# Graph attention layer on one core: two passes over halves of i, half-row gathers, ranks moved up, sorting by one-hot matmuls

## Chip, cores and metric

The kernel runs on one core of a Trainium2 chip. The metric is the device time of one execution in microseconds, as a median of several. The engines are TensorE (PE), VectorE (DVE), ScalarE (ACT), GpSimd (POOL) and SyncE (SP), whose queue issues most DMAs.

## What is computed

```python
h = maximum(layernorm(x), 0)                 # x: 2048 x 128
XW = h @ W                                   # 128 x 128 weights
s_col = XW @ a[0, :128]; s_row = XW @ a[0, 128:]
den = exp(leaky_relu(s_row[:, None] + s_col[None, :], 0.01))   # 2048 x 2048
num = A @ den                                # A: 2048 x 2048, under 1% nonzero, dense f32
att = where(num != 0, den / num, 0)
out = x + A @ (att @ XW)
```

## The kernel before

**The idea.** The exponential of the leaky sum is a maximum of two products, one of exp(s_row) and exp(s_col) and one of their hundredths. After division by a factor of column j it is max(gp[k] * w[j], p[k]). The kernel sorts the columns j by c = s_col and cuts them into T = 16 blocks of 128. For a block most nodes k use one of the two forms for all of its columns, and their sums over k come from a small matmul (the carries, L449). Only the nodes whose change of form falls in the block (its members) need a row each. They are packed into S = 32 steps of 126 nodes and two carry rows. A step is a matmul of den_now (128 slots x 128 columns) with 128 gathered rows of A-transposed (L492, L504).

**Setup.** SyncE loads A by blocks of 128 rows into a ring of 4 slots (L223). TensorE turns them (L335), ScalarE copies them to big (L581), and SyncE stores big as adj_t_dram in sixteen pieces of 1 MB (L232). Between the blocks TensorE computes XW and the scores (L380, L392, L399). VectorE compares all scores, one tile of 128 at a time (L733, L738), and TensorE counts matches of later tiles (L420). The counts give rank. GpSimd scatters the rows of table (XW and w) to table_dram by rank (L270) and loads it back sorted (L275). From rank VectorE also works out members, steps and places (L758 to L855), with picks by matmul (L461). The carries use four quadrants of partitions, one tile in four each, and a matmul with fold adds the quadrants up (L469). Then w is spread over all partitions by a diagonal and a matmul of ones (L861, L475).

**Main loop.** The queue of each engine is written out by hand in program order, with semaphores. Steps 0 to 15 (early_step) gather 128 rows of 8 KB (L283), multiply four chunks of 512 columns, and VectorE adds each chunk to the row block of big (L882). VectorE also makes den_now (L872) after a load of the block number to a register (L876). Steps 16 to 31 (late_step) each end a block J. After the adds of a step, VectorE scales the block (L890), ScalarE takes square, logarithm and exponential for 1/num^2 (L631, L634, L636), and VectorE multiplies (att, L897), all in halves of 1024. Three steps behind, TensorE forms att @ XW (L514). When a block is used, SyncE reloads A-transposed into it (L237).

**End.** The sums are copied, turned (L548) and scaled; the last product with A (L566) takes 64 matmuls; results are turned (L556), added to x and stored.

A float32 matmul stands in the trace as two passes, so a count in a trace row is twice the number of matmuls.

Of the kernel before, what the change touches and what calls it, by code (L numbers as in the profile page):

```python
# [21 lines left out]
P = 128  # L22
# [10 lines left out]
def build_gnn(nc, x, adj, w, a, out):  # L33
# [8 lines left out]
    COL_C, COL_S, COL_W, FX = FO, FO + 1, FO + 2, FO + 3  # L42
# [6 lines left out]
    LAG = 3  # L49

    EARLY = 1

# [3 lines left out]
    RANK_FROM = 11  # L56
    RING = 4
    H = N // 2

# [4 lines left out]
    with ExitStack() as ctx:  # L64
# [6 lines left out]

        adj_t_dram = nc.dram_tensor("adj_t_dram", (N + 2 * T, N), F32, kind="Internal").ap()
        adj_t_rows = adj_t_dram[0:N, :].rearrange("(t p) i -> p t i", p=P)
        adj_t_halves = adj_t_dram.rearrange("k (h i) -> (k h) i", h=2)
        table_dram = nc.dram_tensor("table_dram", (N, FX), F32, kind="Internal").ap()
# [3 lines left out]


        big = sb("big", [P, T, N])

# [5 lines left out]
        table = sb("table", [P, T, FX])  # L88

        x_sb = reg_w[:, :].rearrange("p (t f) -> p t f", f=P)  # L90
        pick_row = reg_w[:, :].rearrange("p (t r) -> p t r", r=P)
# [3 lines left out]
        diag = reg_sq[:, :].rearrange("p (t r) -> p t r", r=P)  # L95
        square = reg_sq
        col_bc = reg_n
        c_diag = reg_n[:, :].rearrange("p (t r) -> p t r", r=P)
        scaled = reg_n

# [3 lines left out]
        def temp(*shape):  # L104
# [13 lines left out]
        fold = sb("fold", [P, 2 * T])  # L118
# [3 lines left out]
        iota_tile = sb("iota_tile", [P, T])  # L122
        iota_chunk = sb("iota_chunk", [P, T])
# [8 lines left out]
        smax = sb("smax", [P, 1])  # L132
# [4 lines left out]
        rank_u = sb("rank_u", [P, T], U32)  # L137
        slot_idx = sb("slot_idx", [P, S], U32)
        half_idx = sb("half_idx", [P, 2, EARLY], U32)
        slot_gp = sb("slot_gp", [P, S])  # L140
        slot_p = sb("slot_p", [P, S])
        w_inv = sb("w_inv", [P, T])
# [3 lines left out]
        den_now = sb("den_now", [P, RING, P])  # L146

        xw_now = sb("xw_now", [P, RING, FO])
        before, after, iota_row, w_rep = [xw_now[:, k, :] for k in range(4)]
# [4 lines left out]
        carry_w = temp(T, 2 * T)  # L154

# [5 lines left out]
        zeros = den_now[:, 2:4, :].rearrange("p k n -> p (k n)").bitcast(BF16)  # L161
        stats = row_bc[:, 0:6 * T].rearrange("p (t n) -> p t n", n=6)
# [5 lines left out]
        totals = [ring[:, 3, k * TOTAL:(k + 1) * TOTAL].rearrange("p (t b) -> p t b", b=T) for k in range(2)]  # L168
        wide = ring[:, 3, 2 * TOTAL:2 * TOTAL + S * T].rearrange("p (s b) -> p s b", b=T)
        tied = den_now[:, 0, :].bitcast(BF16)  # L170
        carry_parts = ring[:, 0, :]
        carry_sb = ring[0:2 * T, 1, :]


        sum_t = ring[:, 0, :]
        x_again = ring[:, 1, :].rearrange("p (t f) -> p t f", f=P)
        att_sum = ring[:, 2, :].rearrange("p (t f) -> p t f", f=P)
        prod_t = ring[:, 3, 0:2 * CH].rearrange("p (s n) -> p s n", s=2)
        result = ring[:, 3, 2 * CH:4 * CH].rearrange("p (s g f) -> p s g f", s=2, f=P)

        names = """ld_x ld_w ld_a ident_zero consts tri_ok zeros_ok w_turned w_turned_sb wa_done wa_sb std_ok var_ok
            norm_ok h_turned h_sb xw_done xw_sb c_diag_ok bc_done bc_sb_dve bc_sb_act adj_turned adj_sb dve_step
            compared_ok later_counted smax_ok exps_ok w_in_table rank_ok table_stored table_loaded bound_in_ok
            bound_done prefix_done weights_ok fold_ok carry_done carry_parts_ok fold_done carry_sb_ok carry_stored
            pick_ok pick_done slots_ok diag_ok w_bc_done w_bc_ok den_ok num_done num_added squared logged recip_ok
            w_clamped w_inv_ok scaled_ok att_ok xw_now_ok att_used x_loaded sum_t_sb sum_turned sum_sb prod_done prod_sb
            prod_turned res_ok""".split()
        sems = {n: sem(n) for n in names}
        (ld_x, ld_w, ld_a, ident_zero, consts, tri_ok, zeros_ok, w_turned, w_turned_sb, wa_done, wa_sb, std_ok,
         var_ok, norm_ok, h_turned, h_sb, xw_done, xw_sb, c_diag_ok, bc_done, bc_sb_dve, bc_sb_act, adj_turned,  # L190
         adj_sb, dve_step, compared_ok, later_counted, smax_ok, exps_ok, w_in_table, rank_ok, table_stored,
         table_loaded, bound_in_ok, bound_done, prefix_done, weights_ok, fold_ok, carry_done, carry_parts_ok,
         fold_done, carry_sb_ok, carry_stored, pick_ok, pick_done, slots_ok, diag_ok, w_bc_done, w_bc_ok, den_ok,
         num_done, num_added, squared, logged, recip_ok, w_clamped, w_inv_ok, scaled_ok, att_ok, xw_now_ok, att_used, x_loaded,
         sum_t_sb, sum_turned, sum_sb, prod_done, prod_sb, prod_turned, res_ok) = [sems[n] for n in names]
        ld_adj = [sem(f"ld_adj{s}") for s in range(RING)]
        adj_t_stored = [sem("adj_t_stored0"), sem("adj_t_stored1")]
        gathered = [sem(f"gathered{s}") for s in range(RING)]
        gathered_half = [sem(f"gathered_half{s}") for s in range(EARLY)]
        reloaded = [sem(f"reloaded{t}") for t in range(T)]  # L200
        stored = [sem("stored0"), sem("stored1")]

        PIECE_T = 2
        PIECES = 2 * T // PIECE_T

# [41 lines left out]
        def _(pool):  # L247
# [56 lines left out]
            for h in range(2):  # L304
# [3 lines left out]
                for s in range(EARLY):  # L308
                    gather_half(s, h)
# [692 lines left out]
```

## Time and profile before

| | |
|---|---|
| median of 3 runs (lowest to highest) | 361.23 us (359.96 to 362.61) |
| the profiled execution | 360.28 us, its span 358.1 us |
| mean granted clock of TensorE | 0.957 |
| busy: PE, DVE, ACT, POOL | 315.2, 246.5, 153.1, 70.2 us |
| moved to and from HBM | 89.70 MB |

The span runs from the first to the last instruction; 2.2 us of the execution lie outside it. Busy time is the union of the instructions of an engine.

### The profile page before, as it was taken

What the parts mean: (1) busy time and instruction counts of PE and PEld (TensorE: products, weight loads), DVE (VectorE), ACT (ScalarE), POOL (GpSimd) and SP (SyncE); (2) the same over time, 40 slices, a digit from 0 to 9 for tenths busy, and PEclk for the clock granted to TensorE, in tenths of its full rate; (3) what the DMA queues carried; (4) which work ended last, traced back from release to release, by engine and by line L of the source; (5) the groups of instructions that cost most, each with busy time, mean ns of one, the idle gap of its engine ahead of it and who ended that gap; (6) DMA issues with size and microseconds to landing.
All of it is one profiled execution on the core that took longest, in us unless ns stands there. A gap on an engine that the chain in (4) does not pass through costs nothing.

```text
span 358.1 us, 4128 instructions
## 1 busy us (share of the span) xinstructions
PE 315.2 (88%) x1192; PEld 155.8 (44%) x1193; DVE 246.5 (69%) x427; ACT 153.1 (43%) x188; POOL 70.2 (20%) x82
## 2 busy tenths in 40 slices
PE   7999886297806999999949999999999989999995
PEld 2787775224202444444414444344444435444442
DVE  2971799889103788889999999999999973000001
ACT  1558796001304000000298888888899860000000
POOL 2000000377116223223220221342312000000000
PEclk9999998589967999999996999999999999999999
DMA  7988899999996889888861678767743477000002
GB/s 256 422 302 328 307 369 371 397 366 351 352 328 213 356 299 318 307 288 318 313 242 48 237 304 338 294 248 304 309 193 124 178 285 234 0 2 29 0 29 59
DMA packets 17875, 89.70 MB, mean 250 GB/s; under 512 B 1698, under 2 KB 3876, under 8 KB 9764
## 3 DMA queue, kind: packets, MB, share of 16 engines
q1 hardware_dynamic: 12276, 53.55, 40.5%
q0 software_dynamic: 5536, 35.70, 27.1%
q10 hardware_dynamic: 48, 0.26, 0.2%
q8 instruction: 8, 0.13, 0.1%
q14 instruction: 7, 0.06, 0.1%
HBM read 70.35 MB, written 19.16 MB: 250 GB/s over the span
## 4 chain that ended last, share of the span: by engine, by line
PE 41%; DVE 19%; issue 12%; POOL 5%; DVEq 4%; DMA 3%; ACT 3%; ACTq 0%; POOLq 0%
PE ps L492 19%; PE ps L566 15%; POOL table_dram L270 5%; DVE big L882 5%; DVE big L897 5%; DMA table<-table_dram 3%; PE ps L514 3%; DVE reg_w L733 3%; DVEq L876 3%; DVE reg_sq L733 3%; PE ps L475 2%; DVE den_now L738 1%; DVE reg_n L890 1%; PE ps L504 1%; ACT reg_sq L634 1%
## 5 line engine op out<-in xcount | busy, mean ns | idle before, releaser
L492 PE MATMUL ps<-ring,den_now 128*128 128x512 f32 x248 | 118.3, 604 | 6.5 <-DVE big L882 6.4
L882 DVE SCALAR_TENSOR_TENSOR big<-big,goes_on,ps 128x512 f32 (+1 forms) x98 | 82.0, 882 | 6.6 <-PE ps L492 5.6
L492 PEld LDWEIGHTS ps<-ring,den_now 128*128 128x128 f32 x248 | 46.5, 192 | 70.5 <-issue 47.5
L514 PE MATMUL ps<-big,xw_now 128*128 (+1 forms) x128 | 65.2, 604 | 1.4 <-DVE big L897 1.4
L631 ACT ACTIVATE reg_sq<-big 128x1024 f32 (+1 forms) x32 | 33.6, 1049 | 71.7 <-DVE big L882 70.2
L566 PE MATMUL ps<-big,ring 128*128 128x512 f32 x128 | 55.4, 592 | 0.0
L283 POOL DMA_INDIRECT ring<-adj_t_dram,slot_idx x31 | 31.2, 1006 | 103.8 <-PE ps L492 99.0
L897 DVE TENSOR_TENSOR big<-reg_n,reg_sq 128x1024 f32<-128x1024 f32 (+1 forms) x32 | 38.9, 1216 | 2.1 <-ACT reg_sq L636 2.0
L890 DVE SCALAR_TENSOR_TENSOR reg_n<-row_bc,w_inv,big 128x1024 f32<-128x1024 f32 x32 | 39.7, 1273 | 0.1
L979 DVE TENSOR_TENSOR ring<-ps,ring 128x512 f32<-128x512 f32 x4 | 2.8, 691 | 53.7 <-PE ps L556 53.7
L514 PEld LDWEIGHTS ps<-big,xw_now 128*128 128x128 f32 x128 | 24.7, 195 | 33.8 <-issue 31.6
L634 ACT ACTIVATE reg_sq<-reg_sq,eps_col 128x1024 f32<-128x1024 f32 x32 | 36.8, 1150 | 1.1
L581 ACT COPY big<-ps 128x512 f32<-128x512 f32 x64 | 32.5, 617 | 10.1 <-PE ps L335 10.1
L566 PEld LDWEIGHTS ps<-big,ring 128*128 128x128 f32 x128 | 24.1, 190 | 29.2 <-issue 28.9
L636 ACT ACTIVATE reg_sq<-reg_sq 128x1024 f32<-128x1024 f32 x32 | 33.8, 1057 | 1.1
L335 PE MATMUL ps<-ident,ring 128*128 128x128 f32 x256 | 30.8, 274 | 2.8 <-ACT big L581 1.8
L335 PEld LDWEIGHTS ps<-ident,ring 128*128 128x128 f32 x256 | 28.1, 141 | 5.4 <-issue 3.6
L650 ACT COPY ring<-ps 128x512 f32<-128x512 f32 x4 | 2.3, 586 | 59.2 <-PE ps L566 59.2
L270 POOL DMA_INDIRECT table_dram<-table,rank_u x16 | 17.8, 1110 | 26.1 <-DVE rank_u L748 21.5
L299 POOL TENSOR_SCALAR xw_now<-table 128x128 f32<-128x128 f32 x16 | 15.7, 984 | 16.8 <-PE ps L514 16.4
L872 DVE TENSOR_SCALAR den_now<-reg_w,slot_gp,slot_p 128x128 f32 x32 | 11.0, 342 | 7.2 <-issue 7.2
L475 PE MATMUL ps<-reg_sq,ones 128*128 128x512 f32 x8 | 5.4, 837 | 11.7 <-DVE reg_sq L861 11.7
(166 smaller groups left out, 204.9 us busy)
## 6 DMA issues: line engine op xcount, KB each, us to landing
ring<-in_adj SPq DMA_DIRECT2D x16, 1024.0 KB, 7.4
adj_t_dram<-big SPq DMA_DIRECT2D x16, 1024.0 KB, 6.7
big<-adj_t_dram SPq DMA_DIRECT2D x16, 1024.0 KB, 5.1
table<-table_dram POOLq DMA_DIRECT2D x1, 1048.0 KB, 12.0
out<-ring SPq DMA_DIRECT2D x4, 256.0 KB, 2.3
ring<-adj_t_dram,slot_idx POOLq DMA_INDIRECT x31, 6.7
table_dram<-table,rank_u POOLq DMA_INDIRECT x16, 5.7
adj_t_dram<-ring ACTq DMA_DIRECT2D x1, 256.0 KB, 7.6
```

Of the source, the lines that this page charges most:

```text
L270: nc.gpsimd.indirect_dma_start(out=table_dram, out_offset=bass.IndirectOffsetOnAxis(ap=rank_u[:, t:t + 1], axis=0), in_=table[:, t, :], in ...
L335: last = nc.tensor.transpose(ps[:, C + g, k * P:(k + 1) * P], ring[:, r % RING, t * P:(t + 1) * P], ident[:])
L492: nc.tensor.matmul(ps[:, c, :], den_now[:, k, :], ring[:, k, c * CH:(c + 1) * CH], start=True, stop=True).then_inc(num_done, 1)
L514: nc.tensor.matmul(ps[:, C + c, :], xw_now[:, s, :], big[:, J, c * CH:(c + 1) * CH], start=False, stop=False, skip_group_check=True).then_ ...
L566: last = nc.tensor.matmul(ps[:, C + c, :], att_sum[:, t, :], big[:, t, c * CH:(c + 1) * CH], start=(t == 0), stop=(t == T - 1))
L581: nc.scalar.copy(big[:, g * G:(g + 1) * G, r * P:(r + 1) * P], ps[:, C + g, :].rearrange("p (k i) -> p k i", k=G)).then_inc(adj_sb, 1)
L631: nc.scalar.activation(half, big[:, J, h * H:(h + 1) * H], ACT.Square).then_inc(squared, 1)
L634: nc.scalar.activation(half, half, ACT.Ln, bias=eps_col[:, 1:2]).then_inc(logged, 1)
L636: nc.scalar.activation(half, half, ACT.Exp, scale=-1.0).then_inc(recip_ok, 1)
L882: V.scalar_tensor_tensor(out=part, in0=part, scalar=goes_on[:, bass.ds(s, 1)], in1=ps[:, c:c + n, :].rearrange("p b n -> p (b n)"), op0=AL ...
L890: V.scalar_tensor_tensor(out=scaled[:, half], in0=row_bc[:, half], scalar=w_inv[:, bass.ds(J, 1)], in1=big[:, J, half], op0=ALU.max, op1=A ...
L897: V.tensor_tensor(big[:, J, h * H:(h + 1) * H], scaled[:, h * H:(h + 1) * H], square[:, h * H:(h + 1) * H], ALU.mult).then_inc(att_ok, 1)
```

## The change

- The columns i of A-transposed are split in halves of 1024. All 32 steps run for the first half (pass 0), then for the second (pass 1): 64 half-steps g. A gather brings 128 rows of 4 KB; the ring has eight half slots, and den_now eight. A half-step is two matmuls and one VectorE add of 1024.
- Blocks of pass 0 are ended one in every second half-step, 16 to 46 (scale_step); those of pass 1 one in each, 48 to 63. att comes two half-steps later, the product three.
- The first half of A-transposed is stored before the first slot. Of the second, one piece is stored at once and each of the other seven waits until two more half-steps are done (num_done).
- The column scores are spread by matmuls right after XW, with a broadcast column as weights (no diagonals); the row scores follow block 3. The comparisons start after the column scores. Counting matmuls follow blocks 7 to 13. The maximum of s comes from one GpSimd reduction over all partitions, which TensorE spreads ahead of block 7; ScalarE computes the exponents after block 8, and the exponential of row_bc after block 9.
- XW is multiplied by w on GpSimd and stored unsorted. w and the node numbers are sorted by a matmul of one-hot rows (lo_hot, 16 GpSimd operations of 128 columns) with sort_in. XW rows are gathered by node_sorted in 16 gathers during the loop.
- Each quadrant of the carries takes a quarter of the columns and all tiles, so that fold goes. The carries of the second half are stored by ScalarE just ahead of its first den.
- den is a Relu on ScalarE, six half-steps ahead, each with a register load.
- The last product begins between the last three products of att.

```diff
+            for k in range(PIECES):
+                if k:
+                    sp.wait_ge(num_done, 2 * k * HC)
+                store_piece(1, k)
...
-                nc.gpsimd.indirect_dma_start(
-                    out=table_dram, out_offset=bass.IndirectOffsetOnAxis(ap=rank_u[:, t:t + 1], axis=0),
-                    in_=table[:, t, :], in_offset=None).then_inc(table_stored, 16)
+                nc.gpsimd.tensor_scalar(lo_hot[:, t, :], iota_row, lo[:, t:t + 1], None,
+                                        ALU.is_equal).then_inc(lo_hot_ok, 1)
...
+            pool.wait_ge(nat_ok, 2)
+            nc.gpsimd.tensor_reduce(top[0:1, 0:1], s_nat[:], mybir.AxisListType.XYZWC, ALU.max).then_inc(max_ok, 1)
...
+                if g >= HALF_RING and g % 2 == 0 and g < HALF_RING + 2 * T:
+                    gather_xw((g - HALF_RING) // 2)
...
+                for t in tiles:
+                    for q in range(4):
+                        last = nc.tensor.matmul(ps[q * 2 * T:(q + 1) * 2 * T, bank, 0:Q], carry_w[:, t, :],
+                                                big[:, t, h * H + q * Q:h * H + (q + 1) * Q],
...
-                V.tensor_scalar(den_now[:, k, :], w_bc[:, bass.ds(J * P, P)], slot_gp[:, bass.ds(s, 1)],
-                                slot_p[:, bass.ds(s, 1)], ALU.mult, ALU.max).then_inc(den_ok, 1)
+                J = nc.scalar.value_load(block_int[0:1, s:s + 1], min_val=0, max_val=T - 1)
+                nc.scalar.activation(den_now[:, k, :], w_bc[:, bass.ds(J * P, P)], ACT.Relu,
+                                     bias=slot_np[:, s:s + 1], scale=slot_gp[:, s:s + 1]).then_inc(den_ok, 1)
```

The first place is TensorE's queue around the scores, where the rows onto ring (L335, L350) are the turned blocks, four columns of ps each. Before:

```order
L380 MATMUL ps<-w_aug,reg_sq 128x130 x16
L335 MATMUL ps<-ident,ring 128x128 x16
L392 MATMUL ps<-reg_sq,xw_now 128x512 x2
L335 MATMUL ps<-ident,ring 128x128 x16
L392 MATMUL ps<-reg_sq,xw_now 128x512 x2
L335 MATMUL ps<-ident,ring 128x128 x32
L399 MATMUL ps<-reg_n,ones 128x512 x2
L335 MATMUL ps<-ident,ring 128x128 x16
L399 MATMUL ps<-reg_n,ones 128x512 x2
```

And changed:

```order
L395 MATMUL ps<-w_aug,reg_sq 128x130 x16
L404 MATMUL ps<-ident,table 128x128 x16
L350 MATMUL ps<-ident,ring 128x128 x16
L412 MATMUL ps<-reg_sq,den_now 128x512 x4
L350 MATMUL ps<-ident,ring 128x128 x48
```

The column scores (L399, now L404) moved from behind block 6 to directly behind XW, and the row scores (L392, now L412) behind block 3.

The second place is TensorE's queue ahead of the first slot; L449 and L459 are carries, L461 and L481 picks. Before:

```order
L449 MATMUL ps<-big,reg_n 32x512 x48
L461 MATMUL ps<-reg_sq,reg_w 128x96 x16
L449 MATMUL ps<-big,reg_n 32x512 x16
L469 MATMUL ps<-ring,fold 32x512 x4
L475 MATMUL ps<-reg_sq,ones 128x512 x4
L480 MATMUL ps<-den_now 128x512 x4
L504 MATMUL ps<-ring,den_now 128x512 x4
```

And changed:

```order
L459 MATMUL ps<-big,reg_n 32x256 x64
L473 MATMUL ps<-reg_sq,reg_w 128x32 x16
L459 MATMUL ps<-big,reg_n 32x256 x24
L481 MATMUL ps<-reg_sq,reg_w 128x96 x16
L490 MATMUL ps<-ident,w_sorted 128x128 x16
L459 MATMUL ps<-big,reg_n 32x256 x40
L508 MATMUL ps<-ring,den_now 128x512 x40
```

The sort (L473) and the spread of w (L490) now stand among the carries, and fold and diagonal matmuls are gone; ten half-steps of slots (L508) follow before the first product.

The third place is ScalarE's queue in the last half-steps: L636 is the register load of den, L637 den itself. Changed (before, L631, L634 and L636 had no den between them):

```order
L647 ACTIVATE reg_sq<-big 128x1024
L649 ACTIVATE reg_sq<-reg_sq,eps_col 128x1024
L651 ACTIVATE reg_sq<-reg_sq 128x1024
L636 TENSOR_LOAD block_int
L636 ISA x2
L637 ISA
L637 ACTIVATE den_now<-reg_w,slot_np,slot_gp 128x128
L647 ACTIVATE reg_sq<-big 128x1024
L649 ACTIVATE reg_sq<-reg_sq,eps_col 128x1024
```

Between two sets of the three functions there is now one den with its register load.

## Rows read from the trace of the kernel before

**Rows 1.** Windows by stage: length, busy us of each engine (instructions), clock, DMA share, GB/s.
```profile
41.80:67.40 25.60, 16.46 (x227) 15.21 (x224) 25.36 (x69) 17.75 (x34) 0.28 (x1) 0.87 0.95 372
67.40:91.20 23.80, 19.20 (x150) 8.85 (x154) 21.12 (x63) 1.75 (x3) 17.77 (x16) 0.85 0.98 363
91.20:116.50 25.30, 11.88 (x44) 3.82 (x37) 3.04 (x6) 6.51 (x10) 8.47 (x10) 0.80 0.84 293
116.50:178.20 61.70, 61.54 (x143) 26.96 (x144) 53.22 (x90) 1.36 (x2) 16.06 (x18) 1.00 0.88 314
178.20:293.70 115.50, 107.74 (x238) 45.01 (x236) 113.25 (x110) 101.32 (x95) 25.63 (x23) 0.97 0.63 241
293.70:358.10 64.40, 60.64 (x164) 28.39 (x164) 7.70 (x12) 2.34 (x4) 0.00 (x0) 1.00 0.17 54
```

**Rows 2.** Timeline of VectorE: start, us, line, operation, idle before and releaser.
```profile
41.79 2.35 DVE L733 TENSOR_SCALAR_CACHE_REDUCE reg_w<-reg_n,c_nat 128x2048 bf16<-128x2048 f32 x1
67.27 0.17 DVE L748 CAST rank_u<-rank 128x16 uint32<-128x16 f32 x1
67.36 0.42 DVE L758 TENSOR_TENSOR reg_n<-rank,iota_tile 128x256 f32<-128x256 f32 x1
107.58 0.25 DVE L859 RECIPROCAL w_inv<-table 128x16 f32<-128x16 f32 x1 [16.43 <-DMA table<-table_dram]
117.43 0.35 DVE L872 TENSOR_SCALAR den_now<-reg_w,slot_gp,slot_p 128x128 f32 x1 [0.40 <-issue]
```

**Rows 3.** Timeline of TensorE, the setup's ends.
```profile
18.90 3.81 PE L380 MATMUL ps<-w_aug,reg_sq 128*128 128x130 f32 x32 [0.17 <-DVE reg_sq L696]
108.53 5.42 PE L475 MATMUL ps<-reg_sq,ones 128*128 128x512 f32 x8 [11.69 <-DVE reg_sq L861]
116.48 3.67 PE L504 MATMUL ps<-ring,den_now 128*128 128x512 f32 x8 [1.67 <-issue]
```

**Rows 4.** Timeline of VectorE, one steady step.
```profile
245.99 0.33 DVE L872 TENSOR_SCALAR den_now<-reg_w,slot_gp,slot_p 128x128 f32 x1
253.29 0.33 DVE L872 TENSOR_SCALAR den_now<-reg_w,slot_gp,slot_p 128x128 f32 x1
```

**Rows 5.** Groups by line: count, then busy us, mean ns, and idle us before.
```profile
L566 PE MATMUL ps<-big,ring 128*128 128x512 f32 x128 | 55.4, 592 | 0.0
L449 PE MATMUL ps<-big,reg_n 128*32 128x512 f32 x128 | 15.1, 626 | 0.0
L897 DVE TENSOR_TENSOR big<-reg_n,reg_sq 128x1024 f32<-128x1024 f32 (+1 forms) x32 | 38.9, 1216 | 2.1 <-ACT reg_sq L636 2.0
L299 POOL TENSOR_SCALAR xw_now<-table 128x128 f32<-128x128 f32 x16 | 15.7, 984 | 16.8 <-PE ps L514 16.4
```

**Rows 6.** Timeline of ScalarE, copies of turned blocks and row exponential.
```profile
45.72 7.86 ACT L581 COPY big<-ps 128x512 f32<-128x512 f32 x16
58.63 2.04 ACT L608 ACTIVATE row_bc<-row_bc,shift 128x2048 f32<-128x2048 f32 x1
```

**Rows 7.** Timeline of GpSimd, first four XW copies.
```profile
114.16 2.37 POOL L299 TENSOR_SCALAR xw_now<-table 128x128 f32<-128x128 f32 x4
```

**Rows 8.** Timeline of TensorE after a wait in the loop.
```profile
187.93 2.08 PE L492 MATMUL ps<-ring,den_now 128*128 128x512 f32 x2 [4.04 <-DVE big L882]
194.45 1.02 PE L492 MATMUL ps<-ring,den_now 128*128 128x512 f32 x2
```

**Rows 9.** Windows, columns as in rows 1: gathers at once, and beside slots.
```profile
150.00:170.00 20.00, 20.00 (x48) 8.90 (x47) 17.66 (x30) 0.00 (x0) 5.64 (x6) 1.00 0.87 304
116.00:123.00 7.00, 6.52 (x16) 2.94 (x16) 4.90 (x10) 0.00 (x0) 1.54 (x2) 1.00 0.91 364
```

**Rows 10.** Timeline of ScalarE in the steady step, starts of two sets.
```profile
242.75 1.06 ACT L631 ACTIVATE reg_sq<-big 128x1024 f32 x1 [0.76 <-DVE big L882]
245.99 1.04 ACT L631 ACTIVATE reg_sq<-big 128x1024 f32 x1
```

**Rows 11.** Timeline of TensorE at the last product's start.
```profile
297.29 3.17 PE L566 MATMUL ps<-big,ring 128*128 128x512 f32 x7
```

More of the change, by code:

```diff
@@ L145, in build_gnn @@
         goes_on = sb("goes_on", [P, S])
[L146 to L149 removed]
+        den_now = sb("den_now", [P, HALF_RING, P])
+        before, after, iota_row, w_rep = [den_now[:, 4 + k, :] for k in range(4)]
         bound_in = temp(T)
@@ new lines, in _, with slots @@
+                last.then_inc(w_bc_done, 1)
+            carries(1, 6, range(6, T))
+            def slots(g):
+                k, b = g % HALF_RING, g % 2 * HC
+                if g == 0:
+                    pe.wait_ge(w_bc_ok, C)
+                    pe.wait_ge(slots_ok, 1)
+                    pe.wait_ge(carry_sb_ok, 1)
+                pe.wait_ge(den_ok, g + 1)
+                pe.wait_ge(gathered[k], 16 * (g // HALF_RING + 1))
+                if g >= 2:
+                    pe.wait_ge(num_added, g - 1)
+                for c in range(HC):
+                    nc.tensor.matmul(ps[:, b + c, :], den_now[:, k, :], half_slots[k][:, c * CH:(c + 1) * CH],
+                                     start=True, stop=True).then_inc(num_done, 1)
@@ new lines, in product @@
+            def product(e):
+                h, J = e // T, e % T
+                if h == 0:
+                    pe.wait_ge(xw_gathered[J], 16)
+                if e == T:
+                    pe.wait_ge(carry_sb_ok, 2)
+                pe.wait_ge(att_ok, e + 1)
+                for c in range(HC):
+                    nc.tensor.matmul(ps[:, C + h * HC + c, :], table[:, J, 0:FO],
+                                     big[:, J, h * H + c * CH:h * H + (c + 1) * CH],
+                                     start=(J == 0), stop=(J == T - 1), skip_group_check=True).then_inc(att_used, 1)
@@ new lines, in copy_sums @@
+            def copy_sums(h):
+                for c in range(HC):
+                    act.wait_ge(att_used, (h + 1) * T * HC - HC + c + 1)
+                    nc.scalar.copy(sum_t[h][:, c * CH:(c + 1) * CH], ps[:, C + h * HC + c, :]).then_inc(sum_t_part, 1)
+            act.wait_ge(slots_ok, 1)
+            act.wait_ge(w_bc_ok, C)
+            for g in range(DEN_LEAD):
+                den(g)
+            e = 0
+            for g in range(STEPS):
+                if g + DEN_LEAD < STEPS:
+                    den(g + DEN_LEAD)
+                while e < BLOCKS and scale_step(e) <= g:
+                    inverse(e)
+                    e += 1
+                if g == product_step(T - 1) + 1:
+                    copy_sums(0)
@@ L960, in _ @@
[L960 to L973 removed]
+            dve.wait_ge(sorted_ok, 1)
@@ new lines, in _ @@
+            dve.wait_ge(adj_t_stored[0], 16 * PIECES)
+            scales, atts = 0, 0
+            for g in range(STEPS):
+                if g == S:
+                    dve.wait_ge(adj_t_stored[1], 16 * PIECES)
+                add(g)
+                while atts < BLOCKS and att_step(atts) <= g:
+                    att(atts)
+                    atts += 1
+                while scales < BLOCKS and scale_step(scales) <= g:
+                    scale(scales)
+                    scales += 1
+                if g == product_step(T - 1) + 5:
+                    scale_sums(0)
@@ L974, in _ @@
+            while atts < BLOCKS:
+                att(atts)
+                atts += 1
+            scale_sums(1)
             dve.wait_ge(x_loaded, 16)
```

691 lines of the change are left out of this document (307 added, 384 removed).

## Prediction

> **What bounds the kernel now.** I read the table by stage first [rows 1]. It splits the span at the first comparison (41.8), the ranks (67.4), the slot tables (91.2), the first slot matmul (116.5), the first scaled block (178.2) and the end of the products (293.7). Until 91.2 the longest chain is VectorE's: scores, sixteen comparisons (25.4 of 25.6 us busy), then small table arithmetic. From 91.2 to 116.5 no engine is busy for half the time: that stretch waits for a DMA. VectorE idles 16.43 us for the sorted table to come back [rows 2], behind a GpSimd scatter that took 17.77 busy us (the stage at 67.40) and behind the stores of A-transposed; TensorE then spreads w in 5.42 us and the first slot starts at 116.48 [rows 3]. From 116.5 to 178.2 TensorE is full (61.5 of 61.7). From 178.2 to 293.7 VectorE is (113.3 of 115.5), and its steady step reads off two den rows: 245.99 to 253.29, 7.30 us [rows 4]. After that TensorE has the last product (55.4 us for 128 passes, 0.43 us each [rows 5]).
>
> **Ranks earlier.** Before, VectorE builds diagonals, waits for column scores that TensorE fits in between transposes, and reduces for the maximum before the first comparison at 41.79 [rows 2]. Now the XW matmuls (end 18.90 + 3.81 = 22.7 [rows 3]) are followed at once by 16 spread matmuls of 128 columns. They are 32 passes like the 32 of L380, so 3.8 us: 26.5. One copy and the two small copies put the first comparison at 28.1, 13.7 earlier. The comparisons and rank arithmetic last 67.27 - 41.79 = 25.5, so they could end at 53.6. They won't: the counting matmuls are tied to transposed row blocks up to the fourteenth, and ScalarE, which frees the banks at 2.05 us a block (7.86 us for 16 copies, so 1.97 to 2.05 [rows 6]), now also does the exponents, a table load and the 2.04 us exponential of the row scores ahead of block ten. Counting from block eight at about 43, six more blocks (12.3) and 5 us of exponents leave the fourteenth copied at 60 and turned at 57. I take the ranks at 59: 8 us earlier, bounds 4 and 13.7. The move also delays block three's transpose by 4 us, and with it the loads that wait for its ring slot; the DMA then has a gap near 28 us, but its work ahead of the first slot is only 27.3 MB (16.8 of A, 8.4 of stores, 2.1 of x and XW), 73 us at the 372 GB/s of the stage at 41.80 [rows 1], so it ends by 80.
>
> **Ranks to slot tables.** Before 67.27 to 91.2, 23.9 us. Added on VectorE: three operations on 256 columns for the sort input and two for the high digit at 0.42 (the row at 67.36 [rows 2]), three small at 0.17, the two sorted copies 0.35: 3.0; the fold reduction (0.37) goes. Added as a wait: row tile and sort need 16 one-hot rows on GpSimd, which start at about 62. The nearest rows are the 128-column tensor_scalar on GpSimd, 2.37 us for four while VectorE sat idle [rows 7] and 984 ns mean over all sixteen [rows 5]. So they end between 71.5 and 78, and then 3.8 us of sort matmuls, after the carries of the first half. VectorE arrives at about 74.5 and waits 1 to 7 us; I take 3. Slot tables at 59 + 23.9 + 2.6 + 3 = 88.5. The other twelve ran beside VectorE's adds, scales and atts. The Trainium skill (SBUF — State Buffer, "Who interferes with whom") makes this a rule: a VectorE instruction with two SBUF inputs contends with a GpSimd one that reads SBUF. By it the sort arithmetic would stretch the one-hots to the upper end, and the wait would be 7 us rather than 3 and the time 4 us longer.
>
> **Tables to first slot.** The scatter, its reload, the diagonals and the 5.42 us spread go. On TensorE there remain the picks (3.8) and 32 spread passes of 128 columns (3.8), both after the pick input at about 84, then ten sixteenths of the second half's carries: before, 128 passes over four quadrants took 15.1 us [rows 5], now half the columns; 80 of them lie between 4.7 (the same per column) and 9.4 (the same per pass), I take 4.7. That ends at 96. ScalarE then copies the carries, issues four DMAs of 0.35 us and makes the first den (0.75 us with its register load: 0.35 and 0.40 idle ahead of it on VectorE before [rows 2]): 98.5, where before it was 116.5. **Gain 18 us**, bounds 10 (everything at its upper end) and 23. TensorE has been waiting some 3 us by then. Before, after 4.04 us idle in the loop, eight passes took 6.5 us, 187.93 to 194.45, where 0.43 each make 3.4 [rows 8]: 3.1 lost; after 1.67 us idle at 116.48 the first eight lost nothing [rows 3]. Between the two I take 1.5.
>
> **The two passes.** TensorE's work is unchanged: 256 passes of slots and 128 of products, 0.43 each. The order changes which engine sets the pace.
> - Half-steps 0 to 15, slots alone: 64 passes, 27.5 us. VectorE has one add of 1.2 in each 1.72. The second half of A-transposed is now stored here. DMA: before, gathers took 304 GB/s at 0.87 busy [rows 9], so some 350 are to be had. The stores come 1.05 MB per two half-steps (3.44 us) beside two gathers of 0.52: 610 GB/s are asked for. But eight gathers are ahead; if the queues share evenly a gather takes 1.7 half-steps, and the lead of 8 runs out at half-step 16, shortly before the stores do. 3 us, bounds 0 and 12 (all 7.3 MB of stores in the way of gathers at 350: 21, less the lead's 9).
> - Half-steps 16 to 47: a block half every second one. TensorE 128 + 60 passes, 80.8 us. VectorE per two: two adds, one scale, one att; in the steady step of before three such pairs and den are 7.30, so an operation is (7.30 - 0.26)/6 = 1.17 and four are 4.7 against TensorE's 5.16. TensorE sets it, and VectorE's late half of before is no longer late.
> - Half-steps 48 to 63: three VectorE operations each, 3.52, and scale now follows the att that frees its buffer directly, so these two cannot overlap; att lasts 1.22 [rows 5] in a pace of 1.17, and a wait comes to it: 0.1 more. 3.62 x 16 = 58, over TensorE's 120 passes, 51.6. den has gone to ScalarE: 16 activations and register loads there; its three functions take 3.24 from the start of one set at 242.75 to that of the next at 245.99 [rows 10], plus den at 0.26 to 0.75: 3.5 to 4.0. It is the same to within its own bound: 1.4 us more, up to 6.
> - After the last slot: three products (5.2), now between passes of the last product, which hide the wait for att; turning the sums 1.9 (16 passes at the pace of L380's 32), VectorE's scaling 1.6 (a 1024-wide operation, 1.2, and its waits); then what came after 297.3 before, 60.8, unchanged [rows 11]. 69.5 in all.
>
> **Sum.** 98.5 + 1.5 + 27.5 + 3 + 80.8 + 58 + 1.4 + 69.5 = 340.2 span. From the first slot to the last product's own stretch before: 297.3 - 116.5 = 180.8; now 340.2 - 60.8 - 100 = 179.4. So the loop gives VectorE's relief back to stores, smaller waits and ScalarE, and the gain is the setup's. The profiled execution was 360.28 for a span of 358.1, so 342.4; the median is 0.95 above it: **343.3**.
>
> **Rivals.**
> 1. The gather of half rows is dearer. This one can end slower than before. After the first slot the DMA moves 29.4 MB of gathers, 7.3 of stores, 14.7 of reloads and 1 of XW, 52.4 in all, over 171 us: 306 GB/s. If the engines yield less than that the loop is DMA-bound; the gain is gone at 52.4 MB in 189 us, 277 GB/s, and at 255 the time is 377. For it: half-size transfers, and 80 issues on GpSimd for 33 (the 16 of the scatter kept it busy 17.77 us [rows 1]). Against it: 364 GB/s from 116 to 123, when gathers ran at once [rows 9], and a stage at 314 with 0.88 busy. The Trainium skill (DMA: Bandwidth & Descriptors, "Measured") gives 341 GB/s for transfers of 1 MB and 138 for 64 KB, and advises at least 1 MiB; the gathers fall to half of that. No run here has transfers of that size alone.
> 2. GpSimd's maximum holds TensorE. A maximum over all partitions is on no row; TensorE waits for it before the transpose of block seven, at about 38, and it can start at 28. Nearest row: 0.98 us for 128 columns by column-wise arithmetic on GpSimd [rows 5], so 1 us is the low end; the high end is open. It costs nothing up to 10 us and one for one beyond; at 20 us the time is 352. The Trainium skill (GPSIMD Engine Reference, "Cross-partition — where GPSIMD wins") gives 247,699 ns for a partition reduction of [128, 2048]; by columns that is an estimate of 1.9 us for sixteen, no cost at all.
> 3. The finer steps cost semaphore time: 0.3 us in each of the last 48 half-steps (a wait on the previous add, one on att, a register load that VectorE and ScalarE don't hide; den showed 0.40 idle ahead of it at 117.43). 343 + 14 = 357. For it: three engines within 5% of each other leave no slack; against it: the steady step before showed no idle time on VectorE.
> 4. Better: comparisons near 13 us earlier and no DMA wait, 334.
>
> **Chances.** Forecast (337 to 350) 0.55; rival 1 0.10, of which 0.07 is slower by over 1%; rival 2 or late one-hots, 350 to 356, 0.12; rival 3 0.13; rival 4 0.10. The range leaves out rival 1 and half of rival 4's tail: 333 to 358. One per cent, 3.6 us, is about what a measurement of this kernel can tell from no change: faster than 357.6 has 0.55 + 0.12 + 0.10 + 0.08 = 0.85, within 1% 0.08, slower 0.07.
>
> **What would show it.** First comparison at 28; ranks near 59; the first den matmul at 98 to 100; PE at nine tenths or more from there on; stages of 28 to 31, 81 and 60 us; VectorE idle before adds in the middle stage and not in the last; gathers that wait for the store only near half-step 16. I am wrong if GpSimd holds the setup (its one-hots or the maximum ending last), or if gathers keep TensorE waiting past half-step 24.

## The result, and the profile after

The changed kernel takes **366.82 us** (median of 4 runs, 365.45 to 367.79) where the kernel before took 361.27 beside it. The ratio is 1.016 (95% interval 1.013 to 1.020): 1.6% slower, a small difference but clear of the noise, where the prediction said 343.3.

The windows by stage (length, busy us of each engine with its instructions, clock, DMA share, GB/s; they answer to [rows 1]). They are cut at the first comparison, the ranks, the slot tables, the first slot matmul, the first product, half-step 48 and the last product's start.

```profile
27.40:58.60 31.20, 26.51 (x298) 23.41 (x296) 28.43 (x67) 27.51 (x55) 5.57 (x4) 1.00 0.87 341
58.60:87.70 29.10, 25.77 (x290) 20.87 (x291) 23.78 (x70) 4.93 (x10) 10.56 (x16) 0.88 0.81 327
87.70:98.50 10.80, 6.94 (x103) 4.79 (x101) 0.19 (x2) 3.10 (x7) 6.74 (x7) 1.00 0.70 228
98.50:146.00 47.50, 39.18 (x81) 14.43 (x81) 26.93 (x22) 18.58 (x32) 28.57 (x30) 0.96 0.97 376
146.00:238.10 92.10, 77.16 (x172) 31.56 (x173) 68.97 (x58) 58.00 (x71) 43.63 (x36) 1.00 0.78 266
238.10:297.50 59.40, 55.66 (x129) 22.47 (x128) 56.02 (x48) 52.07 (x56) 10.82 (x8) 1.00 0.64 221
297.50:366.30 68.80, 63.43 (x164) 29.04 (x164) 8.68 (x9) 7.52 (x10) 0.00 (x0) 1.00 0.14 46
```

The setup gave what was hoped: the first slot matmul is at 98.55 where it was at 116.48 [rows 3]. The next two stages then give all of it back. Between 98.5 and 146 the DMA engines are the busy ones (0.97) and TensorE lacks 8.3 us. Between 146 and 238.1 nothing is full: TensorE 77.2 of 92.1 us, VectorE 69.0, DMA 0.78. Where no engine is full, the thing to look for is a chain: instructions of several engines that wait for each other in a circle.

The costliest groups of the page (busy us, mean ns, then idle us before them and what ended it; L910's answers to L897 in [rows 5]):

```profile
L508 PE MATMUL ps<-ring,den_now 128*128 128x512 f32 x256 | 119.2, 604 | 11.6 <-issue 6.9
L893 DVE SCALAR_TENSOR_TENSOR big<-big,goes_on,ps 128x1024 f32 x64 | 81.8, 1278 | 56.3 <-PE ps L508 55.9
L519 PE MATMUL ps<-big,table 128*128 128x512 f32 x128 | 62.5, 610 | 18.7 <-DVE big L910 18.5
L910 DVE TENSOR_TENSOR big<-reg_n,reg_sq 128x1024 f32<-128x1024 f32 x32 | 39.0, 1219 | 1.0 <-ACT reg_sq L651 1.0
```

Here L508 is the slot matmul, L519 the product, L893 the add, L910 att and L651 ScalarE's reciprocal. TensorE waits 18.5 us for att (L910) ahead of products, and VectorE waits 55.9 us for slots ahead of adds. Each waits for the other. One period of two half-steps, from the timeline of all engines:

```profile
184.65 1.96 PE L519 MATMUL ps<-big,table 128*128 128x512 f32 x4 [1.06 <-DVE big L910]
186.44 3.60 PE L508 MATMUL ps<-ring,den_now 128*128 128x512 f32 x8
186.86 1.06 ACT L651 ACTIVATE reg_sq<-reg_sq 128x1024 f32<-128x1024 f32 x1
188.55 1.28 DVE L893 SCALAR_TENSOR_TENSOR big<-big,goes_on,ps 128x1024 f32 x1 [1.66 <-PE ps L508]
189.75 1.22 DVE L910 TENSOR_TENSOR big<-reg_n,reg_sq 128x1024 f32<-128x1024 f32 x1
191.11 1.96 PE L519 MATMUL ps<-big,table 128*128 128x512 f32 x4 [1.08 <-DVE big L910]
192.90 3.60 PE L508 MATMUL ps<-ring,den_now 128*128 128x512 f32 x8
```

Read it as a chain. The product ends at 186.44; the four passes of the next half-step end some 1.7 us later; the add of that half-step starts at 188.55; att follows it in VectorE's order at 189.75, though its own input, ScalarE's reciprocal, was ready at 187.92; the product waits for att until 191.11. The period is 191.11 - 184.65 = 6.46 us, where twelve passes of 0.43 make 5.16. The second slot group of the period does not help, since VectorE's order has the add of the first ahead of att.

### The profile page after: what moved, and what is told of

The parts are those of the page before. It is cut to its first block, busy times and chain, and to the rows that moved or that the text cites. A ratio compares the mean times of both kernels' runs of the same rounds, so it can differ in the third digit from the quotient of the medians.

```text
span 366.3 us, 4404 instructions
## 1 busy us (share of the span) xinstructions
PE 318.6 (87%) x1391; PEld 165.1 (45%) x1391; DVE 230.9 (63%) x344; ACT 180.1 (49%) x251; POOL 108.0 (29%) x116
## 3 DMA queue, kind: packets, MB, share of 16 engines
q0 software_dynamic: 10000, 35.66, 28.1%
## 4 chain that ended last, share of the span: by engine, by line
PE 65%; DVE 18%; issue 7%; DMA 5%; DVEq 3%; ACTq 1%; ACT 0%; SPq 0%
PE ps L508 19%; PE ps L519 16%; PE ps L539 15%; DVE big L910 6%; PE ps L350 4%; PE ps L459 3%; DMA ring<-adj_t,slot_idx 3%; DVEq L887 2%; DVE reg_w L751 2%; DVE den_now L756 2%; DMA reg_w<-in_x 2%; DVE reg_sq L751 1%; DVE big L893 1%; DVE reg_w L713 1%; PE ps L481 1%
## 5 line engine op out<-in xcount | busy, mean ns | idle before, releaser
L508 PE MATMUL ps<-ring,den_now 128*128 128x512 f32 x256 | 119.2, 604 | 11.6 <-issue 6.9
L893 DVE SCALAR_TENSOR_TENSOR big<-big,goes_on,ps 128x1024 f32 x64 | 81.8, 1278 | 56.3 <-PE ps L508 55.9
L324 POOL DMA_INDIRECT ring<-adj_t,slot_idx x64 | 67.6, 1057 | 99.3 <-PE ps L508 73.3
L508 PEld LDWEIGHTS ps<-ring,den_now 128*128 128x128 f32 x256 | 47.7, 192 | 77.6 <-issue 73.2
L519 PE MATMUL ps<-big,table 128*128 128x512 f32 x128 | 62.5, 610 | 18.7 <-DVE big L910 18.5
L539 PE MATMUL ps<-big,row_bc 128*128 128x512 f32 x128 | 56.3, 594 | 2.0 <-DVE row_bc L917 1.3
L647 ACT ACTIVATE reg_sq<-big 128x1024 f32<-128x1024 f32 x32 | 33.7, 1054 | 35.8 <-DVE big L910 23.4
L637 ACT ACTIVATE den_now<-reg_w,slot_np,slot_gp 128x128 f32 x64 | 31.0, 487 | 35.8 <-PE ps L508 24.9
L519 PEld LDWEIGHTS ps<-big,table 128*128 128x128 f32 x128 | 22.1, 189 | 58.2 <-issue 48.7
L910 DVE TENSOR_TENSOR big<-reg_n,reg_sq 128x1024 f32<-128x1024 f32 x32 | 39.0, 1219 | 1.0 <-ACT reg_sq L651 1.0
L539 PEld LDWEIGHTS ps<-big,row_bc 128*128 128x128 f32 x128 | 24.0, 190 | 31.7 <-issue 30.1
L350 PE MATMUL ps<-ident,ring 128*128 128x128 f32 x256 | 33.0, 285 | 2.1 <-ACT big L586 2.0
L651 ACT ACTIVATE reg_sq<-reg_sq 128x1024 f32<-128x1024 f32 x32 | 33.8, 1057 | 1.0
L350 PEld LDWEIGHTS ps<-ident,ring 128*128 128x128 f32 x256 | 30.2, 148 | 3.8 <-issue 2.4
L310 POOL DMA_INDIRECT table<-xw_dram,node_sorted x16 | 22.1, 1382 | 4.9 <-issue 4.9
L459 PE MATMUL ps<-big,reg_n 128*32 128x256 f32 x256 | 14.4, 380 | 0.0
```

Source lines behind the costliest of these rows:

```text
L324: nc.gpsimd.indirect_dma_start(out=half_slots[k], out_offset=None, in_=adj_t[h], in_offset=bass.IndirectOffsetOnAxis(ap=slot_idx[:, s:s + ...
L350: last = nc.tensor.transpose(ps[:, C + g, k * P:(k + 1) * P], ring[:, r % RING, t * P:(t + 1) * P], ident[:])
L508: nc.tensor.matmul(ps[:, b + c, :], den_now[:, k, :], half_slots[k][:, c * CH:(c + 1) * CH], start=True, stop=True).then_inc(num_done, 1)
L519: nc.tensor.matmul(ps[:, C + h * HC + c, :], table[:, J, 0:FO], big[:, J, h * H + c * CH:h * H + (c + 1) * CH], start=(J == 0), stop=(J == ...
L539: last = nc.tensor.matmul(ps[:, c, :], att_sum[:, t, :], big[:, t, c * CH:(c + 1) * CH], start=(t == 0), stop=(t == T - 1))
L647: nc.scalar.activation(sq, big[:, J, h * H:(h + 1) * H], ACT.Square).then_inc(squared, 1)
```

## The experiments

Every run stands beside runs of the kernel before on its chip (medians 360.05 to 361.23 us), and each ratio is to those. These medians differ by up to 1.2 us, so runs of different chips (1 to 4, 5 to 8, 9 to 11) are compared by ratio. A first product's time is the start of the first L519 group in the one profiled execution; an edit that adds or drops lines shifts the numbers (L508 is L505 in run 3).

**1 and 2. Is it the chain?** Two ways to loosen it, the first by a later product, the second by an earlier att.

```diff
-    LAG = 3
+    LAG = 4
```

> The changed kernel with the product one half-step later (four behind scale, not three); nothing else. Theory A, the chain: in half-steps 16 to 47 of the changed kernel the period of two half-steps is 6.46 us because product waits for att, att stands behind the add of the same even half-step, that add waits for the slots, and the slots stand behind the product before. With one more half-step between, the period falls to TensorE's 5.2 and the time by 14 x 1.3 = 18 us, to 349 (0.965 of the kernel before). Theory B, the DMA still sets the pace there (0.74 busy, 248 GB/s): no more than 2 us. Theory C, VectorE's and ScalarE's own lengths with their waits set it: a period of about 6, 6 us off.

```diff
     def att_step(e):
-        return scale_step(e) + 2
+        return scale_step(e) + (1 if e < T else 2)
```

> The changed kernel with att of the first pass one half-step earlier, behind the add of the odd half-step, so that it no longer stands behind the add whose slots follow the last product; the second pass as it was. Theory A (the chain) expects the same as from the later product: VectorE waits for ScalarE's reciprocal until about 0.3 us before the even add would begin, att pushes that add by 0.6 us, the period is 5.2 to 5.5 and the time 349 to 353. Theory B (DMA): no more than 2 us off. Theory C (a wait for ScalarE takes its place): period above 6.

With the later product 350.2 us, ratio 0.967 (0.961 to 0.973); with the earlier att **346.92**, ratio 0.959 (0.953 to 0.964), 2 us under the range expected of it. TensorE's timeline of the second, same stretch:

```profile
185.65 1.88 PE L519 MATMUL ps<-big,table 128*128 128x512 f32 x4
187.37 3.60 PE L508 MATMUL ps<-ring,den_now 128*128 128x512 f32 x8
190.80 1.88 PE L519 MATMUL ps<-big,table 128*128 128x512 f32 x4
192.52 3.60 PE L508 MATMUL ps<-ring,den_now 128*128 128x512 f32 x8
```

The period is 190.80 - 185.65 = 5.15 and no wait is left in this stretch. No instruction was removed, so VectorE's and ScalarE's throughput did not set the 6.46: the order did. The later product gives the same 5.15:

```profile
145.61 1.88 PE L519 MATMUL ps<-big,table 128*128 128x512 f32 x4
150.76 1.88 PE L519 MATMUL ps<-big,table 128*128 128x512 f32 x4
```

But it is also one half-step later at the end, and there TensorE has nothing to put in its place; the timeline of that run at the last product, and the changed kernel's:

```profile
274.99 9.69 PE L539 MATMUL ps<-big,row_bc 128*128 128x512 f32 x16 [3.71 <-issue]
```

```profile
297.50 7.11 PE L539 MATMUL ps<-big,row_bc 128*128 128x512 f32 x16 [0.64 <-issue]
```

After 3.71 us idle, sixteen passes took 9.69 us instead of 7.11. The granted clock of that run was 0.50 from 275 to 279, its lower level of 1.2 GHz. Idle time and slower passes together are 5.65 us more, enough for the 3.3 us between the two cures.

**3 and 4. The late first product.** It starts at 145.96 and the prediction's terms give 137.4. TensorE's slots of half-steps 11 and 16, and that product:

```profile
120.88 1.96 PE L508 MATMUL ps<-ring,den_now 128*128 128x512 f32 x4 [0.53 <-DMA ring<-adj_t,slot_idx]
134.60 1.96 PE L508 MATMUL ps<-ring,den_now 128*128 128x512 f32 x4 [0.54 <-issue]
145.96 1.96 PE L519 MATMUL ps<-big,table 128*128 128x512 f32 x4 [0.63 <-DVE big L910]
```

Are the stores of the second half, released one per two half-steps, in the way of the gathers? Both runs take the pacing out, the second with the later product too.

```diff
             for k in range(PIECES):
-                if k:
-                    sp.wait_ge(num_done, 2 * k * HC)
                 store_piece(1, k)
```

> The changed kernel with the eight stores of the second half of A-transposed issued at once, not one per two half-steps. They then run from about 79 to 100 us, where the DMA engines are 0.16 busy from 80 to 90. Theory D (the paced stores take the gathers' share of the DMA in half-steps 8 to 19): half-step 16 starts at 127 to 128 and not at 134.6, and the wait before the first product goes too, 9 us off, 358. Theory E (GpSimd's issue of gathers and XW gathers, 1.25 us each, three for two half-steps, sets the pace there): the half-steps stay above 1.9, 3 us off. Against both, the gathers of the first slots might land late behind the stores and the first slot start after 98.6: then nothing is won.

> Later product and unpaced stores together. If chain and stores are two separate costs, the gains add: 18 and 9, 340 us, 0.94 of the kernel before. If both were one DMA cost, the sum is no more than the larger of the two, 349.

364.35 us, ratio 1.007 (1.005 to 1.010), and 347.44, ratio 0.959 (0.953 to 0.965): 2.5 us under the changed kernel and 2.8 under run 1, where 9 were expected in both. In run 3 the first product comes at 142.52, but the first slot only at 102.51 instead of 98.55, so most of what was won with the gathers was lost ahead of them: ScalarE's issues of the second half's carries lasted 5.42 us in this run and 1.73 in the changed kernel, and GpSimd's eighth gather waited 9.77 us for them to land, where it waited 4.61 in the changed kernel. The rows of run 3, then the issues in the changed kernel:

```profile
94.16 5.42 ACTq L618 DMA_DIRECT2D adj_t<-ring  x4
101.76 0.49 ACT L634 ACTIVATE den_now<-reg_w,slot_np,slot_gp 128x128 f32 x1 [7.63 <-issue]
```

```profile
106.13 0.94 POOL L321 DMA_INDIRECT ring<-adj_t,slot_idx  x1 [9.77 <-DMA adj_t<-ring]
```

```profile
95.11 1.73 ACTq L621 DMA_DIRECT2D adj_t<-ring  x4
```

**5 and 6. GpSimd's issue pace.** GpSimd issues two slot gathers and one XW gather per two half-steps, each 0.94 us and 0.30 us apart. In the changed kernel a pair takes 113.16 - 109.42 = 3.74 us, where TensorE needs 3.44:

```profile
109.42 0.94 POOL L324 DMA_INDIRECT ring<-adj_t,slot_idx  x1 [0.30 <-PE ps L508]
113.16 0.94 POOL L324 DMA_INDIRECT ring<-adj_t,slot_idx  x1 [0.31 <-PE ps L508]
```

In these two runs the XW gathers come 8 half-steps later, first without the pacing of the stores, then with it.

```diff
-                if g >= HALF_RING and g % 2 == 0 and g < HALF_RING + 2 * T:
-                    gather_xw((g - HALF_RING) // 2)
+                if g >= HALF_RING + 8 and g % 2 == 0 and g < HALF_RING + 8 + 2 * T:
+                    gather_xw((g - HALF_RING - 8) // 2)
```

> The changed kernel with the stores of the second half of the turned adjacency free of their wait (as in the run before that did this alone, 364.35 us) and with the 16 row gathers of XW issued 8 half-steps later, so that GpSimd issues one gather per half-step instead of 1.5 until half-step 16. Theory E (GpSimd's issue pace, 1.25 us per gather back to back, sets half-steps 7 to 19 once the stores are out of the way): 19 half-steps took 1.94 us each and go down towards TensorE's 1.72, first product at about 139 to 140 instead of 142.5, time about 361. Theory D (the DMA queues are full whatever GpSimd does): first product within 0.7 us of 142.5, time about 364.

> The changed kernel with the XW gathers alone issued 8 half-steps later; the stores stay paced by the half-steps. If GpSimd's issue is what paces half-steps 1 to 19 in the changed kernel: first product at about 143 instead of 146, time about 364. If there the landing of the gathers beside the paced stores sets it: the first product moves by under 1 us, time about 366.5. Either way the chain of 6.45 us in half-steps 20 to 47 stays as it is.

Without the pacing: 364.4 us, ratio 1.011 (1.007 to 1.015), first product 142.41. No gain, so my theory of the issue pace fell for that kernel. There GpSimd waits 0.78 to 0.94 us for TensorE ahead of each gather up to 121 us, and TensorE shows no wait but started late (102.22), after 8.57 us of idleness, and its granted clock was 0.50 until about 108. With the pacing: 363.92 us, ratio 1.011 (1.007 to 1.015), first product 141.95 instead of 145.96. In the time this is a gain of half a per cent, and its interval overlaps that of the changed kernel (1.013 to 1.020). The profiles say it more clearly: beside the paced stores, the XW gathers among the slot gathers made the first product 4.0 us later here, and 2.7 in the pair of runs 2 and 7 (144.45, then 141.75). Whether it is GpSimd's issue time or the transfers of the XW rows themselves these runs do not separate. TensorE's timeline of run 6, and its windows:

```profile
98.44 27.22 PE L508 MATMUL ps<-ring,den_now 128*128 128x512 f32 x56 [3.90 <-ACT den_now L637]
126.34 1.96 PE L508 MATMUL ps<-ring,den_now 128*128 128x512 f32 x4 [0.68 <-DMA ring<-adj_t,slot_idx]
```

```profile
99.00:101.00 2.00, 2.00 (x5) 0.91 (x4) 0.00 (x0) 1.55 (x4) 0.00 (x0) 0.67 1.03 399
101.00:103.00 2.00, 2.00 (x3) 0.76 (x3) 1.28 (x1) 1.55 (x4) 0.94 (x1) 0.50 0.47 187
126.00:132.00 6.00, 4.41 (x9) 1.65 (x10) 3.42 (x3) 0.98 (x2) 4.01 (x5) 1.00 1.03 422
```

Fourteen half-steps run without a wait that the timeline shows; the last six before the first product take 141.95 - 126.34 = 15.6 us, 2.60 each where 1.72 is TensorE's own. The DMA moves some 420 GB/s there: 1.09 MB in 2.60 us. Per half-step it has one gather (0.52 MB), half a store (0.52) and half an XW gather (0.03): 1.08. This stretch runs at the pace of the DMA engines.

**7 and 8. Both cures, and stores held only until the carries have landed.**

> The attention product of the first half one half-step earlier (346.92 us alone) together with the XW gathers 8 half-steps later, stores paced. If the chain and the issue pace are separate losses, the gain of the second adds to the first: about 344 to 346, period of two half-steps 5.15. If the later start only shifts slack: 347.

```diff
-                if k:
-                    sp.wait_ge(num_done, 2 * k * HC)
+                if k == 0:
+                    sp.wait_ge(carry_stored[1], 64)
```

> As the run beside it, and the stores of the second half are not paced by half-steps but held only until the carries of the second half have landed, so that ScalarE's four carry issues (1.73 us in the changed kernel, 5.42 us where the stores ran ahead of them) do not queue behind them and the first slot stays near 98.6. Best version: first product at about 139, time about 341. If the eight unpaced stores then delay the first gathers instead, half-steps 1 to 7 are late by about 5 us and the time is 345 to 347.

The first: 345.21 us, ratio 0.959 (0.955 to 0.962), the same ratio as the earlier att alone: the later XW gathers show in its first product, not clearly in its time. The second: 346.84, ratio 0.964 (0.959 to 0.968), first product at 144.37 instead of 141.75. Carries no longer queue, yet nothing is won: all eight stores now start behind the carries, which GpSimd's gather sees landed at 102.16, when the gathers need the engines. The second branch of the expectation held: when the bytes move is what counts.

**9 and 11. The idle DMA time of the setup.** In the changed kernel one store of eight is issued at once and the others wait for slots. Between 80 and 90 us the DMA engines have little to do, then nothing:

```profile
80.00:85.00 5.00, 3.47 (x44) 2.73 (x36) 4.90 (x10) 0.00 (x0) 0.00 (x0) 1.00 0.32 121
85.00:90.00 5.00, 5.00 (x47) 5.00 (x45) 2.62 (x13) 1.76 (x3) 1.09 (x1) 1.00 0.00 0
```

```diff
-                if k:
+                if k > 3:
                     sp.wait_ge(num_done, 2 * k * HC)
```

> The product one half-step earlier and the XW gathers 8 half-steps later (345.21 us together), and the first four of the eight 1 MB stores of the second half released at once, the other four still paced. Theory B (the DMA engines' throughput is what is left): from 91 us to the first product they run full at 420 GB/s, but in the changed kernel they stand idle from 82 to 90 us (121 GB/s, then 0); 3 MB moved there are 7.2 us of transfers out of the way of the gathers. First product at 136 to 138 instead of 141.75, time 340 to 342. Rival (the landing of the gathers is slow for another reason, such as their 128 row descriptors): first product at 141 to 142, time 345.

> The changed kernel with the four stores released at once and nothing else. Theory B alone, with GpSimd's issue pace (1.87 us per half-step) still there: first product at about 142 to 143 instead of 145.96, time 363 to 364, the period of half-steps 20 to 47 unchanged at 6.45. If the bandwidth is no bound: 366.8.

With the two cures **339.9 us**, ratio 0.940 (0.934 to 0.947). The same windows and TensorE's timeline of that run:

```profile
80.00:85.00 5.00, 3.47 (x44) 2.73 (x37) 4.90 (x10) 0.00 (x0) 0.00 (x0) 1.00 1.02 412
85.00:90.00 5.00, 5.00 (x47) 4.99 (x45) 2.60 (x13) 1.76 (x3) 1.09 (x1) 1.00 0.88 352
```

```profile
98.59 35.96 PE L508 MATMUL ps<-ring,den_now 128*128 128x512 f32 x76 [3.95 <-ACT den_now L637]
135.62 1.96 PE L508 MATMUL ps<-ring,den_now 128*128 128x512 f32 x4 [1.07 <-DMA ring<-adj_t,slot_idx]
137.41 1.88 PE L519 MATMUL ps<-big,table 128*128 128x512 f32 x4
```

Alone on the changed kernel the four stores give 361.64 us, ratio 1.002 (0.999 to 1.004): the first product at 137.83 (8.1 earlier in the profile, of which 1.0 is an earlier first slot, at 97.54; 1.5% in the ratios), more than the 142 to 143 expected, and the chain still there:

```profile
137.83 1.95 PE L519 MATMUL ps<-big,table 128*128 128x512 f32 x4
139.62 3.60 PE L508 MATMUL ps<-ring,den_now 128*128 128x512 f32 x8
144.27 1.96 PE L519 MATMUL ps<-big,table 128*128 128x512 f32 x4 [1.06 <-DVE big L910]
```

144.27 - 137.83 = 6.44. In shares of the kernel before, the parts add up within the noise: 5.8% (att earlier), 0.5% (XW later) and 1.5% (four stores) are 7.7%, and all three together measured 7.6% (1.016 to 0.940). The last two overlap in the profiles, though. In run 11 the XW gathers stand among the slot gathers as before, and yet TensorE shows no wait over 0.3 us before half-step 18; from first slot to first product it takes 40.3 us, and 38.8 in run 9. So the XW gathers cost some 1.5 us once the stores are out of the way, and the stores are the larger part.

**10. A stretched comparison.** In the changed kernel one 128-column comparison on VectorE lasts 3.58 us and its neighbours 0.35, beside a GpSimd multiplication of XW by w. Here that multiplication is moved behind GpSimd's sixteen one-hots.

```diff
             pool.wait_ge(w_clamped, 1)
+            pool.wait_ge(lo_ok, 1)
+            for t in range(T):
+                nc.gpsimd.tensor_scalar(lo_hot[:, t, :], iota_row, lo[:, t:t + 1], None,
+                                        ALU.is_equal).then_inc(lo_hot_ok, 1)
             nc.gpsimd.tensor_tensor(table[:, :, 0:FO], table[:, :, 0:FO],
...
-            pool.wait_ge(lo_ok, 1)
-            for t in range(T):
-                nc.gpsimd.tensor_scalar(lo_hot[:, t, :], iota_row, lo[:, t:t + 1], None,
-                                        ALU.is_equal).then_inc(lo_hot_ok, 1)
```

> The run beside it, and GpSimd scales XW (3.62 us, 44.57 in the changed kernel) after the 16 one-hot comparisons instead of before them. If that instruction is what stretched VectorE's 128-column comparison to 3.58 us beside it (0.34 elsewhere): that row falls back to 0.34, the first comparison pass ends 3.2 us earlier, the first slot comes at about 95.3 and the time is 3 us under the run beside it. If VectorE was held there by something else: within 1 us of it. A third way: the VectorE operations that then lie beside it at 72 us grow by as much and the slot tables come no earlier.

338.45 us, ratio 0.940 (0.931 to 0.948): 1.4 us under the run beside it, less than these runs can tell apart, with the first slot at 97.21 instead of 98.59. The rows of VectorE and GpSimd in the changed kernel:

```profile
44.57 3.62 POOL L299 TENSOR_TENSOR table<-table,w_nat 128x2048 f32<-128x2048 f32 x1
44.75 3.58 DVE L756 SCALAR_TENSOR_TENSOR den_now<-reg_n,c_nat,den_now 128x128 bf16<-128x128 f32 x1
```

and in this run:

```profile
45.21 0.34 DVE L758 SCALAR_TENSOR_TENSOR den_now<-reg_n,c_nat,den_now 128x128 bf16<-128x128 f32 x1
70.55 3.60 POOL L304 TENSOR_TENSOR table<-table,w_nat 128x2048 f32<-128x2048 f32 x1
70.61 3.82 DVE L845 TENSOR_TENSOR reg_n<-reg_n 128x256 f32<-128x256 f32 x1
```

The comparison is back at 0.34, and another two-input operation, 0.42 us in the changed kernel (there L843), now lasts 3.82. The first slot comes 1.4 us earlier, not 3.2: the third way of the expectation came, in part, and the stall goes where the multiplication goes.

## Why the prediction was wrong

**The step that failed is the term "Half-steps 16 to 47: ... TensorE sets it", 80.8 us.** From step 16 (134.60) to 238.12 it took 103.5, 22.7 more. It compared busy sums, VectorE 4.7 us against TensorE's 5.16 per two half-steps, and took the larger for the period. It did not follow product, slots, add, att, product around. Counted from rows I had, that loop is a product (1.72), four slot passes (1.72), an add and an att at 1.17 to 1.22 each, so 5.8, over 5.16 before any delay between engines. With the delays the rows of the period have 1.79 for the product, 2.11 to the add, 1.20 to att and 1.36 to the next product: 6.46. Fourteen periods at 1.3 too much are 18 us. The first two experiments show it: the period falls to 5.15 when the order alone is changed. Run 2 gives back 19.9 us in all, for its steps 16 to 19 also took 9.6 us (134.88 to 144.45) instead of 11.4. The prediction had listed "VectorE idle before adds in the middle stage" as a sign of being right; it was the sign of the chain. Its other sign, TensorE at nine tenths or more from 98 us on, did fail: 39.2 of 47.5 us, then 77.2 of 92.1.

**The term for DMA waits, 3 us, was too small.** The first product was due at 137.4 (130.5 and four half-steps) and came at 145.96, 8.6 late: 4.1 of it before step 16, the rest in steps 16 to 19 (11.4 us for 6.9), of which run 2 puts 1.8 down to the order. With the 3 us of the term that is 9.8 of waits, within its bound of 12, which stood for all stores in the way of the gathers. The prediction had seen that 610 GB/s are asked for beside the paced stores, and had counted on a lead of eight gathers to last until half-step 16. It did not: TensorE first waited for a gather at step 11 (120.88), though the engines gave 420 GB/s where 350 had been taken. Runs 9 and 11 show the larger source, stores paced into this stretch while the engines stood idle at 80 to 90. Runs 6 and 7 show the smaller one, which the term had not: XW gathers between the slot gathers, 2.7 to 4.0 us beside paced stores. A third was not tried: the eighth gather waits for the carries to land and is issued only at 101.94, so the lead was not whole from the start.

The other terms:
- First comparison 28.1: 27.39. Ranks 59: 58.55. Slot tables 88.5: 87.7, with 2.56 us of waiting for the sort where 3 stood. First slot 98.5: 98.55. VectorE's timeline (it answers to [rows 2]):

```profile
27.39 2.35 DVE L751 TENSOR_SCALAR_CACHE_REDUCE reg_w<-reg_n,c_nat 128x2048 bf16<-128x2048 f32 x1
58.55 0.17 DVE L765 TENSOR_TENSOR rank<-rank,ps 128x16 f32<-128x16 f32 x1
78.62 2.29 DVE L854 TENSOR_TENSOR reg_w<-reg_n,den_now 128x2048 f32<-128x2048 f32 x1 [2.56 <-PE ps L473]
```

- Clock, 1.5 us: the windows of run 6 show 0.67 and then 0.50 for some 3.4 us after 3.9 us of idleness, 1.7 us lost. Right in kind and size.
- Half-steps 48 to 63 and den, 59.4: 59.4, in part by luck. The first four still ran at the chain's pace (238.12 to 251.03, 12.9 us), the other twelve took 46.5 where the sum's 3.71 each make 44.6. In the steady part, from 272.58 on, a half-step is 3.72, as forecast. Tail 69.5: 68.8.
- With the order, the XW gathers and the stores mended, the first product came at 137.41 and the span was 338.5, where the sum had 137.4 and 340.2. The sum was that of a kernel whose order does not wait and whose stores start early.

The rivals. The dearer half-row gather did not come: 420 GB/s with half rows in the windows above, where 277 would have cancelled the gain. The Trainium skill (DMA: Bandwidth & Descriptors, "Where 436 GB/s comes from") puts the ceiling of the 16 ports at 435 GB/s, and says that for transfers between HBM and SBUF a limit of about 358 binds. The busiest windows here show 420 to 422: under the first, but well over the second, so here the measurement decides. The efficiency by size of the Trainium skill (DMA: Bandwidth & Descriptors, "Measured"), weighed in the prediction, did not show in these queued gathers of 0.52 MB. GpSimd's maximum took 0.34 us, under the 1.9 that the prediction estimated from the Trainium skill's figure. Semaphore time in every fine step (rival 3) is not what it was, since the last sixteen half-steps, at 3.71 each on average, are what the sum had without it; yet its number, 357, was the nearest, and the true mechanism, a chain through the same semaphores, stood among no rivals. Only rival 1 reached past 366.8, for a reason that did not occur. That den on ScalarE alone costs or gives anything was not tried.

## What to carry to other kernels

When a change interleaves stages more finely, add up the loop from an instruction back to itself through every engine and its in-order queue, and compare that sum with the busiest engine's; in the profile the sign is a steady stage with every engine under nine tenths and two of them waiting for each other. Moving one operation one step earlier in an engine's order was worth 20 us here and cost nothing. Release background transfers when the DMA engines are idle, not piece by piece beside the stage that asks most of them.

## What the runs showed of the hardware

- A two-input VectorE operation of 0.34 to 0.42 us lasted 3.58 and 3.82 us when it met a GpSimd multiplication of two tensors of 3.6 us, and ended within 0.3 us of it. The Trainium skill (SBUF — State Buffer, "Who interferes with whom") says that a VectorE instruction with two SBUF inputs contends with a GpSimd one that reads SBUF, and that the shared ports are an exclusive lock. Both rows agree: VectorE's started second and could not end before GpSimd's did. Short GpSimd instructions cost little: the sixteen one-hots took 10.56 us beside VectorE's arithmetic, 0.66 each, and 0.59 each is the nearest row with VectorE idle [rows 7].
- Four DMA issues on ScalarE took 1.73 us in the changed kernel and 5.42 in run 3, and ScalarE's first den started 2.70 and 7.60 us after the first of them. The DMA engines were almost as busy in both (0.98 and 1.02 from 94.2 to 99.6 us); the difference between the runs is seven more stores of 1 MB issued ahead. With three more, in run 9, they took 1.77. Why they last longer is not shown.
- GpSimd issues a 128-row gather every 1.24 us at best (0.94 and 0.30 between), 4 KB rows of A and 0.5 KB rows of XW alike. Over the whole kernel the means are 1.06 and 1.38.
